# Splitting the top layer's raw-feature operands in interference instead of in the encoders

### Which function is being tuned?

```python
sr, si = enc(er_...), enc(ei_...)           # x @ W1.T, layer norm, gelu, @ W2.T -> (B, 4, 512)
...                                         # attention over the 4 tokens, output projection
R = einsum('bnd,ned->bne', attn_r, int_Wr) - einsum('bnd,ned->bne', attn_i, int_Wi)
I = einsum('bnd,ned->bne', attn_r, int_Wi) + einsum('bnd,ned->bne', attn_i, int_Wr)
f = cos(phase between tokens i and j) * strength
sup_r, sup_i = einsum('bijd,bjd->bd', f, R), einsum('bijd,bjd->bd', f, I)   # then divided by the norm
...                                         # measurement, amplitude, post layer -> z
h = concatenate([z, r_x], axis=1)
h = maximum(h @ W_top1 + b_top1, 0.0)       # W_top1: 2560 x 512, of which 2048 rows meet r_x
h = maximum(h @ W_top2 + b_top2, 0.0)
y = h @ W_top3
```

### What was edited?

The encoders no longer split or store top operands; in the second product's passes M4 and M5 two DMAs a step copy x and W_top1 from the inputs to DRAM scratch, whole. In interference a step's operands are loaded unsplit into the lo half of `top`; ScalarE writes the hi half, and VectorE subtracts in place. TensorE's `top_step` waits for that subtraction where it waited for the load. New calls stand in the queues of ScalarE and VectorE.

```diff
 # encoders, gpsimd
-                if e == 0:
-                    pool.wait_ge(top_split, X_JOBS)
-                for u in tops_at(s - 2):
-                    store_top(u)
-                    if u + 2 >= X_JOBS and u + 2 < X_JOBS + KT:
-                        load_top(u + 2)
+                if (m, p) in ((1, M4), (1, M5)):
+                    for t in range(2 * k, 2 * k + 2):
+                        if p == M4:
+                            pool.dma_start(scratch["top_x"][t], io["xT"][t]).then_inc(gathered, 16)
+                        else:
+                            pool.dma_start(scratch["top_w"][t], io["w_top"][t]).then_inc(gathered, 16)
 # encoders, scalar and vector
-                for u in tops_at(s):
-                    split_top(u)
...
-                for u in tops_at(s - 1):
-                    split_top(u)
 # interference, gpsimd
             def load_top(c, n):
                 pool.wait_ge(top_used, NT * c + n)
...
+                pool.dma_start(top[:, 0, 1, :].bitcast(F32), scratch["top_x"][row][:, half * HALF:(half + 1) * HALF]
+                               ).then_inc(top_in, 16)
+                pool.dma_start(top[:, 1, 1, :].bitcast(F32), scratch["top_w"][row]).then_inc(top_in, 16)
 # interference, scalar
+            def split_top(c, n):
+                tile = NT * c + n
+                if not isinstance(tile, int) or tile:
+                    act.wait_ge(top_in, 32 * tile)
+                act.activation(top[:, :, 0, :], top[:, :, 1, :].bitcast(F32), ACT.Identity).then_inc(top_hi_done, 1)
             def chunk(c):
                 ends = isinstance(c, int) and c % 4 == 3
+                split_top(c, 3)
                 take(c, 2)
...
+                if not last(c):
+                    split_top(c + 1, 0)
                 take(c, 3)
...
                     split_hi(c + 1, 2)
+                    split_top(c + 1, 1)
                     take(c + 1, 0)
                     negate_a(c + 1, 1)
                     inverse(c + 1, 0)
+                    split_top(c + 1, 2)
                     take(c + 1, 1)
 # interference, vector
+            def split_top(c, n):
+                dve.wait_ge(top_hi_done, NT * c + n + 1)
+                dve.tensor_tensor(top[:, :, 1, :], top[:, :, 1, :].bitcast(F32), top[:, :, 0, :].bitcast(F32),
+                                  ALU.subtract).then_inc(top_split, 1)
                 unit_vector(c, 1)
+                split_top(c, 3)
                 add_squares(c, 2)
...
+                if not last(c):
+                    split_top(c + 1, 0)
                 add_squares(c, 3)
...
                 apply(c, 1, before(5)[1])
                 if not last(c):
+                    split_top(c + 1, 1)
                     add_squares(c + 1, 0)
...
                 apply(c, 2, TERMS)
                 if not last(c):
+                    split_top(c + 1, 2)
                     add_squares(c + 1, 1)
 # interference, tensor
             def top_step(c, n, begin, end):
-                if not first(c) or n:
-                    pe.wait_ge(top_in, 32 * (NT * c + n))
+                pe.wait_ge(top_split, NT * c + n + 1)
```

More of the change, by code:

```diff
@@ L94, in encoders @@
     AHEAD = 3
-    X_JOBS = 4 * KH
     MEANS_AT = M3
@@ L113, in encoders @@
         mean_w = m_.sb("mean_w", [P, P])
-        top_hi = m_.sb("top_hi", [P, 2, D], F32R)
-        top_lo = m_.sb("top_lo", [P, 2, D], F32R)
         acc = m_.psum("acc", [P, 8, BANK])
@@ L143, in encoders @@
         gathered = m_.sem("gathered")
[L144 to L147, removed]
         block = ctx.enter_context(nc.Block())
@@ L228, in stats_at @@
             return ()
[L230 to L250, removed]
         def c_of(name):
@@ L315, in store @@
                                    c_buf[:, c_of(name), 4 * part:4 * part + 4, :]).then_inc(stored[c_of(name)], 16)
[L317 to L329, removed]
             for n in range(SLOTS):
@@ L375, in _ @@
             pool.wait_ge(stored[2], 32 * MATS)
-            pool.wait_ge(gathered, 16 * (1 + NT * CHUNKS + 8))
-            for i in range(2):
-                pool.wait_ge(top_stored[i], 32 * (X_JOBS + KT) // 2)
+            pool.wait_ge(gathered, 16 * (1 + NT * CHUNKS + 2 * KT + 8))
         @block.scalar
@@ L441, in gelu @@
                                bias=ln_b[:, e * KT + f:e * KT + f + 1]).then_inc(gelu_done, 1)
[L443 to L450, removed]
             def deviation(e):
@@ L564, in normalise @@
                                   ALU.mult).then_inc(norm_done, 1)
[L566 to L569, removed]
             def read_means(e):
@@ L1210, in _ @@
                              ).then_inc(next_in, 16)
[L1211 to L1214, removed]
+            sp.dma_start(top[:, 0, 1, :].bitcast(F32), scratch["top_x"][0][:, 0:BANK]).then_inc(next_in, 16)
+            sp.dma_start(top[:, 1, 1, :].bitcast(F32), scratch["top_w"][0]).then_inc(next_in, 16)
             store(CHUNKS - 1)
@@ L1387, in interference @@
         top_in = m.sem("top_in")
+        top_hi_done = m.sem("top_hi_done")
+        top_split = m.sem("top_split")
         top_used = m.sem("top_used")
@@ L1666, in _ @@
             split_hi(0, 0)
+            split_top(0, 0)
             negate_a(0, 0)
@@ L1672, in _ @@
             split_hi(0, 2)
+            split_top(0, 1)
             take(0, 0)
@@ L1675, in _ @@
             inverse(0, 0)
+            split_top(0, 2)
             take(0, 1)
@@ L1847, in chunk @@
                     split_lo(c + 1, 3)
-            for n in range(2):
-                split_lo(0, n)
+            split_lo(0, 0)
+            split_top(0, 0)
+            split_lo(0, 1)
             for t in range(W_LOADS):
@@ L2370, in build @@
     scratch = {
+        "top_x": nc.dram_tensor("top_x", (KT, P, B), F32).ap(),
+        "top_w": nc.dram_tensor("top_w", (KT, P, D), F32).ap(),
         "pre": nc.dram_tensor("pre", (16, GROUP, P, B), F32).ap(),
-        "top_x": nc.dram_tensor("top_x", (KT, 2, P, B), F32).ap(),
-        "top_w": nc.dram_tensor("top_w", (KT, 2, P, D), F32).ap(),
         "top": nc.dram_tensor("top", (DK, P, B), F32).ap(),
```

### What does the profiler show before the change?

One profiled execution on the slowest core, in us unless ns is written; L12 is line 12 of the kernel. 1 busy time (PEld: TensorE's weight loads), 2 busy tenths in 40 slices (PEclk: granted clock), 3 DMA queues, 4 the chain that ended last, 5 costly groups with the idle time before them and its releaser, 6 DMA issues. The chain is left out here.

```text
span 2803.2 us, 36211 instructions
## 1 busy us (share of the span) xinstructions
PE 2663.7 (95%) x13648; PEld 2180.1 (78%) x13648; DVE 1959.0 (70%) x2539; ACT 1184.7 (42%) x1620; POOL 243.1 (9%) x363
## 2 busy tenths in 40 slices
PE   8996999999899999898999999999899999999887
PEld 6874888887788888686788888888677888888675
DVE  6675887889998888686655555554432699899744
ACT  4442344524563355331633434343433445444453
POOL 3162000002000110111000000000000111111000
PEclk9997999999999999999999999999999999999989
DMA  9655764467456766575321111111876434434220
GB/s 360 213 193 193 264 218 144 153 218 282 141 182 225 290 239 222 191 275 172 106 61 60 60 60 60 60 45 47 225 224 193 143 113 131 140 120 125 101 83 30
DMA packets 193942, 445.84 MB, mean 159 GB/s; under 512 B 18834, under 2 KB 82338, under 8 KB 193572
## 3 DMA queue, kind: packets, MB, share of 16 engines
q1 hardware_dynamic: 157860, 321.53, 34.5%
q0 software_dynamic: 35968, 122.79, 12.9%
HBM read 345.16 MB, written 99.09 MB: 158 GB/s over the span
## 5 line engine op out<-in xcount | busy, mean ns | idle before, releaser
L638 PE MATMUL enc_acc<-enc_x_hi,enc_w_hi 128*128 128x512 f32 x1792 | 708.8, 396 | 68.6 <-DVE enc_x_lo L506 36.6
L639 PE MATMUL enc_acc<-enc_x_lo,enc_w_hi 128*128 128x512 f32 x1792 | 704.0, 393 | 0.0
L640 PE MATMUL enc_acc<-enc_x_hi,enc_w_lo 128*128 128x512 f32 x1792 | 703.2, 392 | 0.0
L638 PEld LDWEIGHTS enc_acc<-enc_x_hi,enc_w_hi 128*128 128x128 f32 x1792 | 340.4, 190 | 152.5 <-DVE enc_w_lo L499 40.5
L640 PEld LDWEIGHTS enc_acc<-enc_x_hi,enc_w_lo 128*128 128x128 f32 x1792 | 340.5, 190 | 71.6
L639 PEld LDWEIGHTS enc_acc<-enc_x_lo,enc_w_hi 128*128 128x128 f32 x1792 | 341.0, 190 | 70.3 <-issue 0.5
L390 ACT ACTIVATE enc_w_hi<-keep_carry 128x1024 fp32r<-128x1024 f32 x149 | 157.6, 1058 | 346.6 <-DVE keep_carry L482 258.6
L499 DVE TENSOR_TENSOR enc_w_lo<-keep_carry,enc_w_hi 128x1024 fp32r<-128x1024 f32 x149 | 182.0, 1222 | 122.3 <-ACT enc_w_hi L390 122.2
L1043 PE MATMUL att_ps<-att_s_hi,att_w_hi 128*128 128x512 f32 x512 | 203.1, 397 | 14.4 <-DVE att_s_lo L915 11.9
L1044 PE MATMUL att_ps<-att_s_lo,att_w_hi 128*128 128x512 f32 x512 | 200.2, 391 | 0.0
L1045 PE MATMUL att_ps<-att_s_hi,att_w_lo 128*128 128x512 f32 x512 | 200.0, 391 | 0.0
(11 more groups left out here) (247 smaller groups left out, 4793.7 us busy)
## 6 DMA issues: line engine op xcount, KB each, us to landing
keep_carry<-w_enc SPq DMA_DIRECT2D x256, 512.0 KB, 4.5
enc_w_more<-w_enc SPq DMA_DIRECT2D x128, 512.0 KB, 4.5
pre<-enc_c_buf POOLq DMA_DIRECT2D x32, 1024.0 KB, 5.7
enc_raw<-pre POOLq DMA_DIRECT2D x64, 256.0 KB, 6.4
mixed<-att_out_st SPq DMA_DIRECT2D x32, 512.0 KB, 3.1
attn<-out_out_st SPq DMA_DIRECT2D x16, 1024.0 KB, 4.7
keep_carry<-attn SPq DMA_DIRECT2D x32, 512.0 KB, 4.0
int_top<-top_x POOLq DMA_DIRECT2D x31, 512.0 KB, 4.7
```

Source lines behind the costliest of these rows:

```text
L638: pe.matmul(acc[:, t, :], w_hi[:, s % RING, rows], x_hi[:, s % RING, :], start=k == 0, stop=False)
L639: pe.matmul(acc[:, t, :], w_hi[:, s % RING, rows], x_lo[:, s % RING, :], start=False, stop=False)
L640: last = pe.matmul(acc[:, t, :], w_lo[:, s % RING, rows], x_hi[:, s % RING, :], start=False, stop=k == KH - 1)
```

### What were the times without the change?

| | |
|---|---|
| median of 3 runs | 2804.3 us (2804.09 to 2812.15) |
| profiled execution, its own time | 2805.01 us |
| profiled execution, span | 2803.2 us |
| granted TensorE clock, mean | 0.98 |
| TensorE (PE) busy | 2663.7 us, 95% |
| VectorE (DVE) busy | 1959.0 us, 70% |
| ScalarE (ACT) busy | 1184.7 us, 42% |
| HBM read / written | 345.16 MB / 99.09 MB |

### What did the forecast say?

The prediction took TensorE to bound interference at 54.9 us a chunk of four steps. Its terms, -38 + 3 + 81 + 14 + 1 = +61 us on 2804.3, gave 2864 us, between 2828 and 2898 eight times in ten.

### What happened to the run time?

Run time went up by 2.6%.

The changed kernel takes 2880.6 us (median, 2878.9 to 2883.8) against 2806.1 us (2804.1 to 2812.2): a ratio of 1.0263, 95% interval [1.0244, 1.0282]. The profiled execution took 2880.9 us with a span of 2879.0 us, 75.8 us longer than before.

| us | before | after | difference |
|---|---|---|---|
| encoders, to the first projection of attention | 1331.7 | 1285.4 | -46.3 |
| attention and output projection | 828.8 | 833.1 | +4.3 |
| interference, first top matmul to last on `a` | 438.8 | 556.3 | +117.5 |
| the rest of the span | 203.9 | 204.2 | +0.3 |

What follows compares the result with a forecast made beforehand.

Steps and rivals of the forecast that it cites:

- The main cause: Interference: VectorE reaches the second top step's split at 2351.4 us, TensorE needs it at 2341.1; TensorE waits, losing its lead.
- Encoders: Encoders: removing 48 splits and 96 stores, whose stores made ScalarE wait 52.4 us, gives about 38 us back.
- the DRAM copies: Encoders: the copies to DRAM run behind other work; 3 us allowed for them.
- A chunk in series: Interference: TensorE steps, ScalarE's square and VectorE's chain run in series, 66.5 us a chunk against 54.9; seven times, 81 us.
- The clock term: Interference: TensorE idling 4 to 8 us at a time has its clock cut in part, about 2 us a chunk, 14 us.
- waits that close up: Interference: about 0.6 us taken off the chunk's 67.1 us in series, giving 66.5.
- The start of interference: Beginning of the interference stage: 1 us added.
- VectorE's load: Interference: a split of 1.23 us per step, 4.9 a chunk, takes VectorE from 50.6 to 55.5 us, just over TensorE's 54.9.
- The strongest way to the other side: Interference: VectorE absorbs splits in its 8% idle time, 1 to 2 us a chunk; kernel about 2780 us; faster 0.06.
- step 1's place: Interference: the next chunk's second top step has its split behind the second apply, where VectorE comes at 2351.4, TensorE at 2341.1.

### Why was the prediction right, and which of its steps were not?

The forecast was 2864 us, 2828 to 2898, slower with a chance of 0.91. Measured were 2880.6 us, a ratio of 1.0263 [1.0244, 1.0282]. The sum was +61 us, which on 2804.3 gives 2865; the spans differ by 75.8.

That the time came out this near is in part luck, as errors of both signs met. The encoders gave 11.3 us more than forecast (46.3 against 38 less 3). The seven chunks cost 17.7 us more (7 times 16.1, against 81 and 14 for the clock), and the first chunk with the start of interference 8.1 us more (4.3 ahead of the stage and 4.8 in the first chunk, against 1).

**The main cause**, as forecast: the new subtraction of a top step stands in VectorE's queue where VectorE arrives later than TensorE needs it. TensorE had run up to ten microseconds ahead of VectorE, which hid VectorE's chain of pairs, weights and sums. Now it needs VectorE's subtraction before each step and stood still for it at two of the four (some 3.2 and 7.4 us), and VectorE in turn waited for the squares of TensorE's steps. A chunk (four steps, one for each token) went from 54.8 to 70.9 us. With the same splits in the same places but no longer awaited the kernel took 2794.1 us, 86.5 us less; with all of them awaited but called earlier it took 2810.8 us, 69.8 us less. With no splits at all it took 2762.6 us. So of the 118.0 us that the splits cost in this place, 86.5 came from TensorE waiting for them, and 31.5 from their length in VectorE's queue. Removing the wait removed most of the loss, and so did moving the calls.

**Encoders, forecast -38 and +3 for the DRAM copies, measured -46.3 in all.** The mechanism held: ScalarE waited for the stores to free its pair of buffers (52.4 us from 190 to 280 us), and TensorE did 171 matmuls in 80 us at a granted clock of 0.81. After the change it did 352 at 1.00. With only the 64 stores of the split x left out of the kernel before, it took 2772.4 us instead of 2805.7, and attention began 34.6 us sooner. Both terms were too small, in opposite directions. The copies cost some 11.6 us and not 3: GpSimd issued the 16 copies of x within 7 us, at 322 to 329 us, the DMA engines were full, VectorE waited 12.2 and 7.2 us for two loads of weights, and from 280 to 380 us TensorE did 389 matmuls instead of 440. Without that the encoders would by this estimate have won 57.9 us (46.3 + 11.6): 34.6 by the x stores, as with them alone left out, and some 23 by the 48 splits and the W_top1 stores, a remainder that no run took apart. That the copies were the cause was read from the traces and not tried by a run of its own: the kernel with the same copies and no splits did 390 matmuls in that stretch, the one without copies and without x stores 440.

**A chunk in series, forecast 66.5 us plus 2 for the clock, measured 70.9.** The mechanism held, and two of its three parts to 0.1 us: from the third token's sum of squares to the end of the split that stands ahead of the fourth's, 15.9 forecast and 16.0 measured (2312.66 to 2328.63); on to the end of the split behind the second apply, 22.8 forecast and 22.7 measured (2351.31). The clock term held nearly: after the seven waits of 7.45 us the 12 matmuls of a top step took 4.74 to 5.29 us instead of 2.72 (2341.11 to 2343.83 before), 2.4 us more on average. What was short is the first part, where two steps and a square were put at 28.4 us: it took 31.4 (2281.25 to 2312.66), of which 2.6 are the clock (12 matmuls in 5.28 us, all at a granted clock of 0.50), and 0.4 was not in the sum. The 0.6 us taken off for waits that close up was not given: the round trip of VectorE over ScalarE stayed at 1.6 us. Four of the other six chunks took 1.5 us more than this one in the last part, and no run shows why. Together 2.4 us a chunk, 17 us.

**The start of interference, forecast 1 us, measured about 9.** This step failed: the sum let only seven chunks pay. In the first chunk too VectorE reached step 1's split late (TensorE waited 3.66 us), and interference grew by 117.5 us where seven chunks at 16.1 us make 112.7. The stretch ahead of it grew by 4.3, of which 3.9 is TensorE's wait before its first matmul of the stage: 9.4 us for the first split, where it was 5.5.

**VectorE's load, forecast as 55.5 us against TensorE's 54.9, and so hardly a cost by itself.** This step failed. It took VectorE's busy time, 50.6 us of a chunk, for the time that VectorE's queue needs. The queue needed all 54.8: 1.8 us of gaps between instructions and 2.5 us of waits on ScalarE, most of which recur whether TensorE waits or not, come on top. With the splits kept and not awaited a chunk took 59.8 us, and the kernel 31.5 us more than with none; with ScalarE's 32 splits kept and VectorE's left out it took 2761.3 us, as fast as with none. The error did not reach the sum, because the series was added up from distances in the timeline, gaps and waits included.

The Trainium skill, Perfetto Trace Analysis, section Identifying the Most-Contended Engine, calls occupancy for Vector a fair measure of how close an engine is to its limit. In this kernel 92% occupancy was a full queue, and the measurement decides: by occupancy there were 4.3 us of room a chunk, and 4.9 us of added work would have cost 0.6, but cost 5.0.

**The strongest way to the other side**, VectorE taking the splits in its idle time and the kernel ending at 2780 us, did not come about. Even unawaited the splits cost five microseconds a chunk, not one or two.

**One step on the path that was too narrow.** The forecast singled out step 1's place, behind the second apply, as the bad one. With that call alone moved ahead the kernel took 2881.2 us: the 7.4 us wait went from step 1 to step 2 (8.9 us). With all four calls moved 69.8 us came back. So this place did not carry the loss alone; what each of the other three, or two or three together, would give was not tried.

### What carries over to other kernels?

When work moves into a stage with two engines near their limit, first read from the timeline how far the fast one runs ahead of the slow one; an operand prepared by the slow one just before use ends that lead, and parts of the two engines' work then run one behind the other (here 70.9 us a chunk, where each engine alone needed some 55 to 60). Put such a preparation in the queue where its input has landed and its consumer is not yet there, and look at every step of the loop: here one call of four moved gave nothing, and all four gave 69.8 us. Ask what holds back the issue of background copies: a queue with few waits left issued 16 of them within 7 us. Whether tying them to TensorE's progress would have saved the 11.6 us was not tried. Count the slow engine's room from its waits on the fast one alone, not from 100% less its busy share.

### What did the runs show of the hardware?

VectorE at 92% busy had no room: of 23.7 us not busy in 300, 9.9 were gaps of some 27 ns between 366 instructions and 13.8 waits, nearly all the second half of a round trip over ScalarE. A subtraction of 128x1024 that the profile shows with 1.22 us moved the queue on by 1.14 us.

TensorE's granted clock was low behind waits as short as these, with TensorE busy until the wait: 0.57 in the 4.8 us behind the one of 7.45 us and 0.66 in the 4.3 us behind the one of 3.15 us, that is in part at 1.2 instead of 2.4 GHz. The slow matmuls started 0.43 us apart instead of 0.23.

```profile
2328.60:2332.90 4.30, 4.22 (x13) 3.41 (x14) 2.66 (x7) 3.61 (x5) 0.00 (x0) 0.66 0.00 0
...
2351.30:2356.10 4.80, 4.74 (x13) 3.73 (x13) 4.66 (x8) 1.26 (x2) 0.00 (x0) 0.57 0.01 3
```

These are windows of the changed kernel. The Trainium skill, TensorE: Matmul & The Clock Gate, section What's actually happening, gives the array's clock those two states, an idle one at 1.2 GHz and a busy one at 2.4 GHz. By that, the trace agrees: the slow matmuls stand nearly twice as far apart, and a mean in between is a mix of the two.
